# Three float32r passes for the ternary middle layers and the experts' first layer, with zero products in TensorE's first long waits

### What is the reference?

```python
# four layers in a row on x of (4, 1024, 128), each followed by x = layernorm(x + layer(x))
# 1: a causal transformer of 4 blocks, 16 heads of 8, feed-forward width 512
def _L0_ffn_ref(x, w1_w, w1_s, w2_w, w2_s, h1_w, h1_s, h2_w, h2_s, w3_w, w3_s):
    ...
    h = jax.nn.silu(_tlin(x, w1_w, w1_s)) * _tlin(x, w2_w, w2_s)   # 128 -> 512
    h = jax.nn.gelu(_tlin(h, h1_w, h1_s), approximate=False)       # 512 -> 512
    h = jax.nn.gelu(_tlin(h, h2_w, h2_s), approximate=False)       # 512 -> 512
    return _tlin(h, w3_w, w3_s)                                    # 512 -> 128
# 3: differential attention, 16 heads of 8, no mask
def _L1_ffn_ref(x, switch_w, switch_b, w1, b1, w2, b2):            # 8 experts
    ...
    for e in range(n_experts):
        h = jax.nn.gelu(t @ w1[e] + b1[e])                         # 128 -> 512
        y = h @ w2[e] + b2[e]                                      # 512 -> 128
        mask = (routes == e)[:, None]
        out = jnp.where(mask, y, out)
    out = out * route_prob_max[:, None]
```

### What does the change do?

The middle layers' weights and inputs, and the experts' first-layer weights and input, are split into a high part of type float32r (a ScalarE copy) and a low part, the float32 value minus the high part (GpSimd for weights, VectorE for activations). Each float32 product becomes three float32r products: high by high, high weights by low input, low weights by high input. New buffers lie over old ones where they can; the ternary high weights have buffers of their own, which the experts' take over. The planned costs of the tasks changed, and the whole order is planned anew. Products of zeros are issued ahead of five early tasks. The scratch of dynamic DMA is set to 1024.

```diff
+ZEROS_BEFORE = {("turn2", 1): 14, ("q", 1): 3, ("q", 2): 5}
+SHORT_ZEROS_BEFORE = {("turn_max", 0): 16, ("turn_max", 1): 4}
...
+    for m in range(2):
+        for i in range(FT):
+            add("ACT", ("w_hi", m, i), act_cost(FF), late("later"), 8, signals=("w_hi",))
+            add("POOL", ("w_lo", m, i), pool_cost(FF), [("w_hi", m, i)], 8, signals=("w_lo",))
...
+            add("ACT", ("mul_hi", h, f), act_cost(HALF), [("mul", h, f)] + pv, 1, signals=("mul_hi",))
+            add("DVE", ("mul_lo", h, f), dve_cost(HALF) + 0.06, [("mul_hi", h, f)], 1, signals=("mul_lo",))
...
-                item((which, h, f), 3.45, [(from_, h, g) for g in range(FT)], ("g" + which[1], h, f), 3 + h)
+                split = [("w_lo", int(which == "h2"), g) for g in range(FT)]
+                item((which, h, f), 2.66, [(from_ + "_lo", h, g) for g in range(FT)] + split, ("g" + which[1], h, f), 3 + h)
...
+                if which == "h1":
+                    add("ACT", ("g1_hi", h, f), act_cost(HALF), [("g1", h, f)], 1, signals=("g1_hi",))
+                    add("DVE", ("g1_lo", h, f), dve_cost(HALF) + 0.06, [("g1_hi", h, f)], 1, signals=("g1_lo",))
...
+        add("ACT", ("x_hi", b), act_cost(OWN * P), [("e_copy", b)], 1, signals=("x_hi",))
+        add("DVE", ("x_lo", b), dve_cost(OWN * P) + 0.05, [("x_hi", b)], 1, signals=("x_lo",))
...
-                item(("e_hid", b, e, i), 2 * f32_cost(OWN * P), [("e_copy", b), ("expert", e)] + after_scores,
+                item(("e_hid", b, e, i), 0.72, [("x_lo", b), ("ew_lo", e)] + after_scores,
...
+        add("ACT", ("ew_hi", e), act_cost(FF), [("expert", e), (("h1", "h2")[e // LAYERS], 1, FT - 1)], 8, signals=("ew_hi",))
+        add("POOL", ("ew_lo", e), pool_cost(FF), [("ew_hi", e)], 8, signals=("ew_lo",))
...
+        def under(**shapes):
+
+            with ExitStack() as names:
+                return [names.enter_context(nc.sbuf_tensor(name, shape, F32R)) for name, shape in shapes.items()]
...
+        g1_hi_late, = under(g1_hi1=[P, FT, HALF])
...
+        f1_lo, = under(f1_lo=[P, LAYERS, FF])
...
+        th_los = under(th1_lo=[P, FT, FF], th2_lo=[P, FT, FF])
...
+        mul_lo_late, = under(mul_lo1=[P, FT, HALF])
...
+        own_halves, = under(own_halves=[P, 2, HALF])
...
+        g1_lo, = under(g1_lo=[P, FT, T])
...
+        g1_hi_early, = under(g1_hi0=[P, FT, HALF])
...
+        mul_lo_early, mul_hi = under(mul_lo0=[P, FT, HALF], mul_hi=[P, 2, FT, HALF])
...
+        mul_halves = [(mul_hi[:, h], (mul_lo_early, mul_lo_late)[h][:]) for h in range(2)]
+        g1_halves = [((g1_hi_early, g1_hi_late)[h][:], g1_lo[:, :, h * HALF:(h + 1) * HALF]) for h in range(2)]
...
+        th_his = [sb(f"th{i + 1}_hi", [P, FT, FF], F32R) for i in range(2)]
+        ew1_hi = [w[:, i] for w in th_his for i in range(FT)]
+        ew1_lo = [f1_lo[:, e] for e in range(LAYERS)] + [w[:, i] for w in th_los for i in range(2)]
...
+                def weights_low(m, i):
+                    g.wait_ge(N["w_hi"], value("w_hi", ("w_hi", m, i)))
+                    nc.gpsimd.tensor_tensor(th_los[m][:, i, :], (th1, th2)[m][:, i, :], th_his[m][:, i, :].bitcast(F32), ALU.subtract)\
+                        .then_inc(N["w_lo"], 1)
+
+                def expert_low(e):
+                    g.wait_ge(M["ew_hi"], value("ew_hi", ("ew_hi", e)))
+                    nc.gpsimd.tensor_tensor(ew1_lo[e], ew1[e], ew1_hi[e].bitcast(F32), ALU.subtract).then_inc(M["ew_lo"], 1)
...
+                def keep_filling(n, cols):
+
+                    for t in range(n):
+                        nc.tensor.matmul(bank(PV_BANK)[:, 0:cols], zeros[0:HROWS, :].bitcast(BF16)[:, 0:P],
+                                         zeros[0:HROWS, :].bitcast(BF16)[:, 0:cols], start=True, stop=True)
...
-                def layer(what, w, src, ready):
+                def layer(what, m, halves, ready):
                     def run(h, f):
                         dst = into_bank((what, h, f))
-                        from_ = {"mul": "mul", "g1": "g1"}[ready]
-                        pe.wait_ge(N[ready], max(value(ready, (from_, h, g)) for g in range(FT)))
+                        pe.wait_ge(N["w_lo"], max(value("w_lo", ("w_lo", m, i)) for i in range(FT)))
+                        pe.wait_ge(N[ready], max(value(ready, (ready, h, g)) for g in range(FT)))
+                        cols, (w_hi, w_lo), (hi, lo) = slice(f * P, (f + 1) * P), (th_his[m], th_los[m]), halves[h]
                         for i in range(FT):
-                            mm = nc.tensor.matmul(dst, w[:, i, f * P:(f + 1) * P], src(h)[:, i, :],
-                                                  start=i == 0, stop=i == FT - 1)
+                            nc.tensor.matmul(dst, w_hi[:, i, cols], hi[:, i, :], start=i == 0, stop=False)
+                            nc.tensor.matmul(dst, w_hi[:, i, cols], lo[:, i, :], start=False, stop=False)
+                            mm = nc.tensor.matmul(dst, w_lo[:, i, cols], hi[:, i, :], start=False, stop=i == FT - 1)
...
-                    pe.wait_ge(C["emptied"], value("emptied", ("e_copy", b)))
+                    pe.wait_ge(M["ew_lo"], value("ew_lo", ("ew_lo", e)))
+                    pe.wait_ge(M["x_lo"], value("x_lo", ("x_lo", b)))
+                    hi, lo = (own_halves[:, part, own_cols(b)] for part in range(2))
                     for j in range(2):
-                        f = 2 * i + j
-                        mm = nc.tensor.matmul(dst[:, j * OWN * P:(j + 1) * OWN * P], ew1[e][:, f * P:(f + 1) * P],
-                                              xnT[:, expert_cols(b)], start=True, stop=True)
+                        cols, out_ = slice((2 * i + j) * P, (2 * i + j + 1) * P), dst[:, j * OWN * P:(j + 1) * OWN * P]
+                        nc.tensor.matmul(out_, ew1_hi[e][:, cols], hi, start=True, stop=False)
+                        nc.tensor.matmul(out_, ew1_hi[e][:, cols], lo, start=False, stop=False)
+                        mm = nc.tensor.matmul(out_, ew1_lo[e][:, cols], hi, start=False, stop=True)
...
+                    keep_busy(ZEROS_BEFORE.get((what, *at), 0))
+                    keep_filling(SHORT_ZEROS_BEFORE.get((what, *at), 0), 2 * P)
...
+                def mul_high(h, f):
+                    e.wait_ge(A["pv_done"], ALL_VALUES)
+                    e.wait_ge(N["mul"], value("mul", ("mul", h, f)))
+                    nc.scalar.activation(mul_halves[h][0][:, f, :], hidB[h][:, f, :], ACT.Identity).then_inc(N["mul_hi"], 1)
+
+                def g1_high(h, f):
+                    e.wait_ge(N["g1"], value("g1", ("g1", h, f)))
+                    nc.scalar.activation(g1_halves[h][0][:, f, :], hidA[:, f, tern_cols(h)], ACT.Identity).then_inc(N["g1_hi"], 1)
+
+                def weights_high(m, i):
+                    e.wait_ge(S0["later"], 16 * len(LATE))
+                    nc.scalar.activation(th_his[m][:, i, :], (th1, th2)[m][:, i, :], ACT.Identity).then_inc(N["w_hi"], 1)
...
+                def own_high(b):
+                    e.wait_ge(C["emptied"], value("emptied", ("e_copy", b)))
+                    nc.scalar.activation(own_halves[:, 0, own_cols(b)], xnT[:, expert_cols(b)], ACT.Identity).then_inc(M["x_hi"], 1)
+
+                def expert_high(n):
+                    e.wait_ge(M[f"loaded{n}"], 32)
+                    e.wait_ge(C["full"], value("full", (("h1", "h2")[n // LAYERS], 1, FT - 1)))
+                    nc.scalar.activation(ew1_hi[n], ew1[n], ACT.Identity).then_inc(M["ew_hi"], 1)
...
+                def mul_low(h, f):
+                    v.wait_ge(N["mul_hi"], value("mul_hi", ("mul_hi", h, f)))
+                    hi, lo = mul_halves[h]
+                    nc.vector.tensor_tensor(lo[:, f, :], hidB[h][:, f, :], hi[:, f, :].bitcast(F32), ALU.subtract).then_inc(N["mul_lo"], 1)
+
+                def g1_low(h, f):
+                    v.wait_ge(N["g1_hi"], value("g1_hi", ("g1_hi", h, f)))
+                    hi, lo = g1_halves[h]
+                    nc.vector.tensor_tensor(lo[:, f, :], hidA[:, f, tern_cols(h)], hi[:, f, :].bitcast(F32), ALU.subtract).then_inc(N["g1_lo"], 1)
+
+                def own_low(b):
+                    v.wait_ge(M["x_hi"], value("x_hi", ("x_hi", b)))
+                    hi, lo = (own_halves[:, part, own_cols(b)] for part in range(2))
+                    nc.vector.tensor_tensor(lo, xnT[:, expert_cols(b)], hi.bitcast(F32), ALU.subtract).then_inc(M["x_lo"], 1)
...
-    nc = bacc.Bacc("TRN2", target_bir_lowering=False)
+    nc = bacc.Bacc("TRN2", target_bir_lowering=False, dynamic_dma_scratch_size=1024)
```

More of the change, by code:

```diff
@@ L7 @@
 BF16 = mybir.dt.bfloat16
+F32R = mybir.dt.float32r
 ALU = mybir.AluOpType
@@ L808, in build @@
         v_augs = [sb(f"v_aug{i}", [P, QT, HEADS // 2, SUMS + HD + 1]) for i in range(2)]
-        hids = [sb(f"hid{c}", [P, FT, n * P]) for c, (_, n) in enumerate(CHAIN_TILES)]
+        mul_lo_late, = under(mul_lo1=[P, FT, HALF])
+        hids = [sb("hid0", [P, FT, CHAIN_TILES[0][1] * P])]
+        own_halves, = under(own_halves=[P, 2, HALF])
```

(22 more changed lines are left out.)

### Where does the old version spend its time?

How to read it: one execution, slowest core, us unless ns; L and a number is a source line. 1 busy time by engine, 2 the same in 40 slices (tenths; PEclk the granted TensorE clock), 3 DMA queues, 4 the chain that set the end, 5 groups by cost and what they waited for, 6 DMA issues and landing times.

```text
span 787.2 us, 20027 instructions; the slowest of 8 cores (782.7 to 787.2 us)
## 1 busy us (share of the span) xinstructions
PE 740.8 (94%) x7868; PEld 427.1 (54%) x7868; DVE 597.7 (76%) x1491; ACT 552.1 (70%) x1070; POOL 186.7 (24%) x309
## 2 busy tenths in 40 slices
PE   6799999999999999999999999988999999898996
PEld 5455455655555655546565555543553443334996
DVE  5789999999889988878989889822265779990433
ACT  3267878978887889887888897982341477578542
POOL 2213223414414233322421512130110102320000
PEclk8689999999999999999999999999999998999999
DMA  8445212010102110100210110020111120000000
GB/s 177 103 124 171 67 41 83 23 26 6 42 2 62 30 46 3 29 19 19 73 37 12 36 39 2 9 82 7 54 54 61 55 61 2 2 2 2 1 7 7
DMA packets 38556, 33.04 MB, mean 42 GB/s; under 512 B 6976, under 2 KB 33600, under 8 KB 38208
## 3 DMA queue, kind: packets, MB, share of 16 engines
q1 hardware_dynamic: 37600, 30.97, 14.3%
q10 hardware_dynamic: 864, 0.79, 0.4%
HBM read 16.23 MB, written 0.26 MB: 21 GB/s over the span
## 4 chain that ended last, share of the span: by engine, by line
PE 76%; DVE 10%; ACT 8%; issue 6%; POOL 0%; DMA 0%; POOLq 0%; DVEq 0%; ACTq 0%
PE psum L1353 19%; PE psum L1295 11%; PE psum L1308 10%; PE psum L1476 7%; DVE parts L1755 6%; ACT probs L1639 5%; PE psum L1415 4%; PE psum L1407 4%; PE psum L1324 4%; PE psum L1439 2%; PE psum L1378 2%; PE psum L1545 2%; PE psum L1554 2%; PE psum L1466 1%; PE psum L1394 1%
## 5 line engine op out<-in xcount | busy, mean ns | idle before, releaser
L1639 ACT ACTIVATE probs<-psum 128x512 f32<-128x512 f32 (+1 forms) x736 | 375.5, 587 | 93.7 <-PE psum L1308 51.4
L1755 DVE TENSOR_REDUCE parts<-psum 128x4 f32<-128x512 f32 (+1 forms) x704 | 399.4, 617 | 40.6 <-PE psum L1295 29.3
L1353 PE MATMUL psum<-probs,v_aug 128*18 128x256 f32 (+3 forms) x2816 | 192.2, 386 | 9.1 <-ACT probs L1639 7.5
L1295 PE MATMUL psum<-k_buf,q_buf 64*128 64x512 bf16 (+3 forms) x896 | 195.4, 342 | 4.4 <-DVE parts L1755 2.7
L1308 PE MATMUL psum<-q_buf,k_buf 64*128 64x256 bf16 (+3 forms) x1408 | 187.9, 276 | 4.5 <-DVE parts L1755 2.7
L1324 PE MATMUL psum<-eye,later 64*128 64x128 bf16 (+1 forms) x1280 | 118.4, 209 | 0.0
L1295 PEld LDWEIGHTS psum<-k_buf,q_buf 64*128 64x128 bf16 x896 | 61.6, 95 | 93.0 <-issue 34.0
L1353 PEld LDWEIGHTS psum<-probs,v_aug 128*18 128x18 f32 x2816 | 65.2, 97 | 77.1 <-ACT probs L1639 22.6
L1308 PEld LDWEIGHTS psum<-q_buf,k_buf 64*128 64x128 bf16 x1408 | 72.4, 95 | 53.0 <-issue 18.0
L1324 PEld LDWEIGHTS psum<-eye,later 64*128 64x128 bf16 x1280 | 87.5, 96 | 21.1 <-issue 2.4
L1138 POOL CAST max_bf<-neg_max 128x8 bf16<-128x8 f32 (+1 forms) x60 | 11.8, 197 | 240.7 <-DVE neg_max L1765 219.1
(11 more groups left out here) (171 smaller groups left out, 801.9 us busy)
## 6 DMA issues: line engine op xcount, KB each, us to landing
q_buf<-q_part SPq DMA_DIRECT2D x60, 64.0 KB, 2.0
k_buf<-k_part SPq DMA_DIRECT2D x30, 128.0 KB, 2.3
q_buf<-q_part SPq DMA_DIRECT2D x24, 128.0 KB, 2.8
k_buf<-k_part SPq DMA_DIRECT2D x48, 64.0 KB, 2.0
f<-in_layer_f SPq DMA_DIRECT2D x8, 256.0 KB, 3.9
th<-in_tern_h SPq DMA_DIRECT2D x2, 1024.0 KB, 7.6
f<-in_moe_w SPq DMA_DIRECT2D x8, 256.0 KB, 4.4
th<-in_moe_w SPq DMA_DIRECT2D x8, 256.0 KB, 3.3
```

The lines of the kernel that those rows point to most:

```text
L1295: mm = nc.tensor.matmul(b[:, col:col + m], queries_of(u)[rows, pair, r * P:(r + 1) * P], k_buf[rows, u.layer % 2, pair, kb * HALF:kb * HAL ...
L1353: mm = nc.tensor.matmul(bank(PV_BANK)[32 * h:32 * h + SUMS, c0:u.W], v_augs[u.layer % 2][:, j, u.team // 2 * TEAM + h, (HD + 1) * u.part:( ...
L1639: nc.scalar.activation(probs[:, at % PROBS, 0:u.seen(i)], b, ACT.Exp).then_inc(A["exp_done"], 1)
L1755: taken = nc.vector.tensor_reduce(parts[:, r, h, c:c + m // P], b[:, col:col + m].rearrange("p (c k) -> p c k", k=P), op=ALU.max, axis=AX.X)
```

### How fast was the old version?

| | |
|---|---|
| time, median of 3 | 795.54 us |
| profiled execution | 789.03 us, span 787.2 us (cores 782.7 to 787.2) |
| granted TensorE clock, mean | 0.976 to 0.980 of full |
| PE (TensorE) busy | 740.8 us, 94% |
| DVE (VectorE) busy | 597.7 us, 76% |
| ACT (ScalarE) busy | 552.1 us, 70% |
| POOL (GpSimd) busy | 186.7 us, 24% |
| chain that ended last | PE 76%, DVE 10%, ACT 8% |
| `h1`, `h2` products (L1476) on that chain | 7% of the span |
| `h1`, `h2` records | 128, from 538.4 to 619.5 us |
| experts' first layer (L1545) | 128 records, 720.9 to 778.1 us |

### Faster or slower?

Change in run time: -0.49%.

The changed kernel took 792.83 us (median of 22 runs) beside 796.65 us for the kernel before (22 runs): ratio 0.9951, 95% interval 0.9937 to 0.9965, 3.9 us where 17.5 were forecast. The medians in us are over all runs, while the ratios leave out the slow runs, in which the cores of a die ran at a lower clock.

What follows compares the result with a forecast made beforehand. The prediction took TensorE to set the pace where the change acts. Products, zeros, hand-overs and extra ScalarE passes with scores summed as 795.5 - 12.8 - 6.6 - 4.5 + 3.5 + 3 = 778 us, range 770 to 788 us.

Steps and rivals of the forecast that it cites:

- The products: Ternary middle layers and experts' tail: float32r passes at bf16 pace save 12.8 us over 16 tasks and 6.6 us over 32.
- The rival: All changed products: a 512-column float32r pass takes 0.43 us, tasks lose 28 and 14 us, about 835 us; slower, chance 0.06.
- The zeros: Long TensorE waits at the start: zeros hold the clock at 2.4 GHz and give a lasting 4.5 us.
- The first stretch: 20 to 25 us from the start, clock granted 0.50: holding 2.4 GHz gives back about 2.5 us.
- the second stretch: 40 to 45 us from the start, clock granted 0.50: holding 2.4 GHz gives back about 2 us.
- The hand-overs: Four layer inputs: an extra ScalarE copy and VectorE subtraction, 1.2 us per hand-over, partly covered, cost 3.5 us.
- The copies of the weights: Among 34 extra ScalarE passes that, with the VectorE-bound scores behind the ternary layers, take back about 3 us.
- The other fear: Behind the ternary layers: VectorE-bound scores, which had overlapped with them, share the 3 us loss with the extra ScalarE passes.

### Why was the prediction wrong?

The forecast was 778 us with a range of 770 to 788; the kernel took 792.83 us beside 796.65 before, and on the second chip it was no faster (ratio 1.0007). The main cause: splitting the float32 operands of the cheaper products cost almost all that these products gave. Splitting the inputs of the middle layers cost 11.7 us: in a kernel as slow as the changed one (791.46 us; it differs in the planned order alone), with TensorE's number of products unchanged and only that split left out, the time went down to 779.79 us. Splitting the ternary weights in the causal layers cost 2.9 us when it was added alone to the kernel before (ratio 1.0036, 1.0014 to 1.0059), and 4.7 us on the median of all cores.

- **The products** were forecast at 12.8 us for the middle layers and 6.6 us for the experts, taking a float32r pass at the pace of a bf16 one. The mechanism was right, the size a little high: a 512-column pass took 0.23 us, not 0.22, so 16 tasks at 2.76 us give 16 x 0.68 = 10.9 us. The trace bears it out: from the first gate product to the last middle product TensorE of core 0 was busy for 88.7 us before and for 78.2 with the float32r products and without the input split. A 256-column pass took 0.12 us, not 0.11, so the experts' 32 tasks give 32 x 0.145 = 4.6 us; their stage became 4.8 us shorter, and the experts' part alone gave a ratio of 0.9927 (0.9902 to 0.9951). The rival, that a float32r pass might cost what each of float32's two passes costs, 0.43 us, did not occur at 2.4 GHz. (Its price was also added up wrongly: with its 28 and 14 us and the other terms it comes to about 839 us, not 835.) The Trainium skill's page "TensorE: Matmul & The Clock Gate", section "Part 1: The HAM clock gate", gives 215.7 ns from one 512-column matmul to the next when warm and 426.7 ns when cold; the trace agrees with the cold figure (0.43 us) and lies above the warm one (0.23 us).

- **The zeros**, products of zeros issued in TensorE's early waits, were forecast at 4.5 us, on the ground that they would raise the clock from 0.50 to 1.00 in 20 to 25 and in 40 to 45 us and that this lasts. This step failed as a mechanism, though its size is not excluded. Without the zeros the kernel took 794.59 us against 791.92 with them, 2.7 us (3.6 by the ratios, uncertain by 3.3); on the median of all cores they are worth 0.5 us (788.4 against 787.9). The first stretch was read from one core, the slowest. Four of the eight cores were granted 0.86 to 0.96 there before the change, and on the one that was read TensorE was busy for 3.77 of the 5 us, so that doubling the clock gives back at most 1.9 us, not 2.5. The clock did rise to 1.00 on all cores, but the first exponential came at 37.3 us, where it came at 36.8 before and at 37.8 in the changed kernel without the zeros. In the second stretch nothing came of it: the clock was 0.50 from 30 to 40 us with the zeros too, and from 40 to 45 us its mean over the cores was 0.64 before and 0.66 after.

- **The hand-overs** were forecast at 3.5 us, with a copy and a subtraction of 0.6 us each at four places, partly covered. They cost 11.7 us. This step failed and was the largest error. On core 0 with the split in, middle products waited 7.3 us for their inputs, without it 1.3 us. Two things were left out of the sum. One: VectorE, busy for 49.1 us of the stage with the split and 37.1 without, came about 1 us later to the products of the gates that the next layer reads (the wait ahead of the second half was 3.9 us instead of 1.2, and the copy and the subtraction behind the last gate product are only 1.3 us of it). Two: behind the longer waits TensorE's clock was at half. From the first gate product to the last middle product it was granted 0.93 of its clock with the split and 0.98 without, its middle products took 0.43 us each where it was low, and it was busy 4.9 us longer with the same middle products. The prediction reckoned with that effect at the start of the kernel and not in the new waits that the change makes.

- **The copies of the weights** were put, with everything else on ScalarE and the VectorE-bound scores, at 3 us. The sum did not look at the causal layers at all, where the copies run at 83 to 104 us. Those layers became 7.0 us longer up to the first gate product (median core), of which about 1 us is given back by the time that the middle layers start, since the last causal values now stand ahead of the gates. With the order of the causal layers left as it was and the copies in one block, the copies held ScalarE for 4.28 us, TensorE was busy for 1.59 us of the next 4, and every later exponential was 4.1 us late: TensorE, busy for 473 of 485 us from 40 to 525 us in the kernel before, had no room to make it up. With one copy every 45 us in the same order the delay was 1.6 us and the kernel took 787.53 us instead of 791.46. So in that order the price is one of placement more than of work. In the changed kernel, whose new order spreads the copies from 83 to 104 us, it is not shown how the time is lost: its 384th exponential, counted from the first, came 1.5 us earlier than before, its 576th 4.1 us later. The other fear, the VectorE-bound scores behind the ternary layers, cost about 0.4 us on six cores of the changed kernel and 2.9 us on two.

With the terms as measured, -10.9 - 4.6 for the products, -2.7 for the zeros, +11.7 for the inputs and +2.9 for the weights make about -3.6 us. That it is close to the 3.9 us timed on the first chip is luck, as the last three terms were timed on the second chip, where the whole change gave no gain (ratio 1.0007): about 4 us are missing there. The medians over all cores on that chip close better: -10.9 for the middle products, and as measured -4.9 for the experts' part, -0.5 for the zeros, +12.0 for the inputs and +4.7 for the weights make +0.4 us, beside a measured +1.8 us.

### What carries over to other kernels?

A cheaper product that needs prepared operands has to be costed with its preparation: every step between a producer and TensorE's next product is a wait, and here the waits of 2 to 4 us were paid a second time in half-clock products behind some of them. Weights can be prepared early, but a block of copies on the engine that feeds a saturated TensorE was lost nearly in full (4.28 us of copies, 4.1 us of delay); let in one piece at a time, it cost 1.6 us. A clock that was read on one core can be another on its neighbours, and a gain of the slowest core can be a loss of the typical one: look at all cores for both. Test each part of such a change alone: here the experts' part, in whose stage TensorE waited for no split operand, gained more (ratio 0.9927) than the whole (0.9951 and 1.0007).

### What did the runs show of the hardware?

- A float32r product of 128x128 by 128x512 took 0.23 us at the granted clock of 1.00 and 0.43 us at 0.50; one of 256 columns took 0.12 us. It appears as one matmul record, a float32 product as two.
- A copy of 128x512 from float32 to float32r took 0.64 us on ScalarE (eight in a row 4.28 us, 0.54 each), a subtraction into float32r 0.70 us on VectorE and 1.27 us on GpSimd.
- Sixteen products of zeros (64x128 by 64x256, bf16) from 29.5 to 33.1 us did not bring the clock back: it was 0.50 from 30 to 40 us (core 4), though TensorE was busy for 5.00 of the 5 us from 30 to 35. Larger ones (128x128 by 128x128, float32) from 12.0 to 20.5 us were followed by 1.00 from 20 to 25 us on all cores. Whether the shape, the type or the moment makes the difference is not shown.
- The same program was granted different clocks at the same moment on different cores: 0.50 to 0.57 on four and 0.86 to 0.96 on four from 20 to 25 us (kernel before).
